# One more scan state in the norm stage, and GpSimd's attention work tied to the ends of scan states

## The chip, the cores and the metric

The kernel runs on one core of one Trainium2 chip. The core has five engines that matter here: PE (TensorE: matrix products and transposes, results in PSUM), VectorE (DVE in the profile), ScalarE (ACT), GpSimd (POOL) and SyncE (SP, which issues DMAs). Each works through its own list of instructions in order and waits on semaphores for the others. The metric is the device time of the whole program in microseconds. It was 2493.61 us at the median of three runs.

## What is computed

Eight sequences of 512 tokens with 128 features go through two layers, all in float32. The first layer adds three things to its input: a branch with a selective scan (Mamba) followed by a filter with several norms and a small network, a mixture of two experts for each sequence, and the input itself. The second layer adds attention (16 heads of 64, rotary positions, causal) and a mixture of two experts for each token. Cut to what matters here:

```python
# Mamba, for each of 16 states n (DELTA, u: 256 channels x 512 tokens)
h[t] = exp(delta[t] * A[n]) * h[t-1] + delta[t] * u[t] * B[t, n]
y[t] += h[t] * C[t, n]
...
y = (y + u * D_skip) * silu(res)          # then the filter: norms, q, k, small network, experts
...
q, k = q * cos + rotate(q) * sin, k * cos + rotate(k) * sin
attn = softmax(causal(q @ k.T) / sqrt(64)) ; out = (attn @ v) @ wo.T + bo
out += experts of each token (2 of 8), on rows sorted by expert
```

## The kernel before

One lap handles one sequence, and there are eight. Three sequences are in work at once: sequence b is in its filter and attention, the scan of the next one (f in the code) runs beside it, and the token experts of the one before (t) are finished. A lap has two stages.

The **norm stage** (`phase_1`) runs the filter of b as 29 steps. Between them stand the token experts of t (three parts for each of 15 row tiles), the start of f (convolution, gates, `DELTA`) and, at the end, the first scan states of f. The order is written out by hand in the list `PHASE_1`; `EARLY_AT` says behind which filter step which part of which early state comes. Step 23 centres the expert layer's norm, steps 24 and 25 take its root and finish it, 26 to 28 do the same for the next layer's norm; step 28 writes the last normalised tile, `XN2`, which everything in the next stage reads.

The **attention stage** (`phase_2`) runs 8 pairs of heads in 32 steps, four query tiles to a pair; PE computes scores two steps ahead, VectorE takes row maxima (L1843), ScalarE exponentials (L1339) and copies (L1347), PE transposes (L1050) and weighs values (L1065). Beside it go the other scan states of f. The list `PIECES` spreads their three parts evenly over the 32 steps.

A scan state on VectorE has three parts: the product `D1 = DU * B` with B's row from PSUM (L1537), the scan `HS` of `DA` and `D1`, both in SBUF (L1542), and the product `HC = HS * C` with C's row from PSUM (L1564). GpSimd then sums it: `Y += HC` (L1967, `front_step`), and after state 15 multiplies by the gate (`front_end`, L1972). `HC` has two buffers, so the product of state n waits for the sum of n-2; the early states share one buffer, which lies where attention's first exponentials go.

GpSimd also has, in the attention stage: the rope of each half pair (`add_rotated`, 16 times: a product with the cosine, L1978, and the addition of the swapped and rotated half, L1981, which SP's DMA brings), eight gathers of expert rows of t by indirect DMA (L1992), their sum (L1997), the weighing of token rows (L2007), and eight scatters of them by indirect DMA (L2017), from which SP then loads the sorted rows `XG`. PE's scores of a pair wait for both its ropes. SP's swap of half m waits for the rope of m-2, and VectorE's rotation (L1837) of half m for the swap of m-1. `PLACE_AT`, `NUMBER_AT` and `KEEP_AT` name the steps in which VectorE writes the small tables of places (casts of 128x8 at L1819 and L1824).

Before the change the ropes stand in the step in which their projection is made, and gathers and scatters stand with a state as `ROWS_WITH` says: GpSimd waits for the end of that state's scan, then moves two tiles of rows, then adds the same state's product. The sums and the ropes themselves wait only for their data.

Ahead of the first lap a **front** runs the first sequence's start and its 16 states alone, with nothing of attention beside it.

Of the kernel before, what the change touches and what calls it, by code (L numbers as in the profile page):

```python
# [39 lines left out]
STATES = 16  # L40
# [4 lines left out]
PAIRS = HEADS // 2  # L45
# [78 lines left out]
def build(nc, xT, weights, vecs, conv_rows, dt_w, a_log, moe, experts,  # L124
          row_biases, cos, sin, identity, causal, row_of, in_u_w, outT):
    ctx = ExitStack()
    with ctx:
# [114 lines left out]
        dve_passed, pool_passed, sp_passed = (ctx.enter_context(nc.semaphore(f"{e}_passed")) for e in ("dve", "pool", "sp"))  # L242
# [27 lines left out]
        scan_d = signal("scan_d", STATES)  # L270
# [129 lines left out]
        PARTS_AFTER = (0,1,2,1,2,1,2,1,2,1,2,1,2,2,2,1,2,1,2,1,1,1,1,2,2,1,2,1,2,1)  # L400
        assert len(PARTS_AFTER) == F_STEPS + 1 and sum(PARTS_AFTER) == len(TOKEN_PARTS) - 2

        EARLY = 2
        EARLY_AT = {23: ((0, 0),), 24: ((0, 1),), 25: ((0, 2), (1, 0)), 26: ((1, 1),), 27: ((1, 2),)}
        PHASE_1 = [("o", 0), ("x", 0), ("t", TOKEN_PARTS[0]), ("t", TOKEN_PARTS[1]), ("f", -1)]
        PHASE_1 += [("t", u) for u in TOKEN_PARTS[2:2 + PARTS_AFTER[0]]]
        part_ = 2 + PARTS_AFTER[0]
# [37 lines left out]
        def read_before(key, of):  # L445

            keys = list(F_USES)
            for k in reversed(keys[:keys.index(key)]):
                if F_USES[k][0] in of and F_USES[k][1] is F_USES[key][1]:
# [7 lines left out]
        STEPS = N_TILES // 2  # L457
        RING = [G[1], G[0], FM, G[4]]
        V_BANK = [G[2], G[3], FM, G[0]]
        PROJECT_AT, OUT_STEP = (2, 3), 1  # L460
        PLACE_AT, NUMBER_AT, KEEP_AT, RETURN_STEP = 2, 9, 19, 12
        ROWS_WITH = {EARLY: (("gather", 0), ("gather", 1)), EARLY + 1: (("gather", 2), ("gather", 3)), EARLY + 2: (("gather", 4), ("gather", 5)),
                     EARLY + 3: (("gather", 6), ("gather", 7)), EARLY + 4: (("weigh", 0), ("add", 0)),
                     EARLY + 5: (("scatter", 0), ("scatter", 1)), EARLY + 6: (("scatter", 2), ("scatter", 3)),
                     EARLY + 7: (("scatter", 4), ("scatter", 5)), EARLY + 8: (("scatter", 6), ("scatter", 7))}
        STORE_AFTER, ROWS_AFTER = 9, 13
        TURN_STEPS = (24, 26, 27, 28)

        FIRST = EARLY + 1
        PIECES = {s_: [] for s_ in range(STEPS)}  # L470
# [24 lines left out]
        guest = {}  # L495
# [1437 lines left out]
        def _(pool):  # L1933
# [91 lines left out]
                    for n in range(EARLY):  # L2025
                        front_step(f, n, True)

            def moved_rows(b, f, t, k):

                if k not in ROWS_WITH:  # L2030
                    return
                if f is not None:

                    pool.wait_ge(scan_d.sem, scan_d.at(f, k + 1))
                    pool.sem_inc(pool_passed, 1)
                for what, i in ROWS_WITH[k]:
                    if what == "gather" and t is not None:
                        gather(t, i)
                    elif what == "add" and t is not None:
                        add_picks(t)  # L2040
                    elif what == "weigh":
                        weigh_rows(b)
                    elif what == "scatter":
                        scatter(b, i)

            def phase_2(b, f, t):
                add_rotated(b, 0)
                add_rotated(b, 1)
                moved_rows(b, f, t, EARLY)
                if f is not None:  # L2050
                    front_step(f, EARLY)
                for s in range(STEPS):
                    key = guest[s][0] if s in guest else (None, None)
                    if key[0] == "proj":
                        add_rotated(b, key[1])
                    for k, part in PIECES[s]:
                        if part == 2:
                            moved_rows(b, f, t, k)
                            if f is not None:
                                front_step(f, k)  # L2060
                if f is not None:
                    front_end(f)

            def front(b):
                front_skip(b)
                front_du(b)
                front_copy(b)
                for n in range(STATES):
                    front_step(b, n)
                front_end(b)  # L2070

# [82 lines left out]
```

## Time and profile before

| | us |
|---|---|
| median of three runs | 2493.61 (2491.66 to 2501.01) |
| the profiled run's own time | 2502.42 |
| its span, first to last instruction | 2500.5 |
| PE busy | 2057.5 (82%) |
| VectorE busy | 1680.5 (67%) |
| ScalarE busy | 1187.7 (47%) |
| GpSimd busy | 951.3 (38%) |
| granted TensorE clock, mean | 0.909 |

The shares are averages over stages with different limits: in the front VectorE works almost alone, in a norm stage GpSimd has little to do, and in an attention stage all engines are in use. A granted clock of 1.00 is 2.4 GHz, one near 0.5 is 1.2 GHz. Rows of the trace name an engine, a line of the code, the tile written and the tiles read; buffer numbers and trailing digits of names are cut, so `D` is `D1`, `XN` is also `XN2`, and `REG` is the large region that many tiles share.

### The profile page before, as it was taken

How to read it: one execution, taken by the hardware profiler on the slowest of the kernel's cores; microseconds unless marked ns; L12 is line 12 of the kernel's file. 1: busy time of each engine (PE TensorE's matmuls, PEld its weight loads, DVE VectorE, ACT ScalarE, POOL GpSimd, SP SyncE). 2: the span in 40 equal slices, each digit the busy share in tenths (PEclk: the TensorE clock that was granted, in tenths of full speed). 3: DMA queues.
4: the chain of work that ended last, by engine and by line, in shares of the span. 5: the costliest groups of instructions: out<-in, count | busy, mean ns of one | idle time of the engine just before them, and what ended most of it. 6: DMA issues, size and time to landing. Idle time of an engine off the chain costs nothing.

```text
span 2500.5 us, 38952 instructions
## 1 busy us (share of the span) xinstructions
PE 2057.5 (82%) x11640; PEld 1430.8 (57%) x11640; DVE 1680.5 (67%) x2937; ACT 1187.7 (47%) x2702; POOL 951.3 (38%) x581
## 2 busy tenths in 40 slices
PE   4147788998899888998889878998889988989985
PEld 1013366665567556665566556665566655666764
DVE  2975678558965798558865788558876588645431
ACT  1214366345643466345653456344663456424631
POOL 0330366106920386106930277104850077203501
PEclk9558789999999999999999989998999998999997
DMA  2000002231123212231113212231123211142233
GB/s 103 0 0 17 17 35 71 91 109 43 57 70 113 69 51 74 90 110 40 61 64 119 68 42 84 67 106 56 43 68 116 85 45 55 65 133 71 71 105 116
DMA packets 82452, 175.06 MB, mean 70 GB/s; under 512 B 11448, under 2 KB 42560, under 8 KB 81984
## 3 DMA queue, kind: packets, MB, share of 16 engines
q1 hardware_dynamic: 78144, 164.05, 19.0%
q0 software_dynamic: 4096, 8.40, 1.1%
q8 instruction: 107, 1.75, 0.3%
q14 instruction: 105, 0.86, 0.1%
HBM read 123.71 MB, written 15.14 MB: 56 GB/s over the span
## 4 chain that ended last, share of the span: by engine, by line
PE 50%; DVE 22%; issue 14%; ACT 6%; POOL 4%; DMA 3%; SPq 1%; DVEq 0%; ACTq 0%; POOLq 0%
PE G L1065 7%; DVE HS L1542 7%; PE G L1050 5%; PE FM L1039 3%; PE FC L1027 3%; PE G L943 3%; PE G L954 3%; PE G L937 3%; ACT REG L1347 2%; DMA MW<-moe 2%; PE G L1082 2%; PE FM L907 2%; DVE maxes L1843 2%; DVE HC L1564 2%; PE FM L749 2%
## 5 line engine op out<-in xcount | busy, mean ns | idle before, releaser
L1542 DVE TENSOR_TENSOR_SCAN HS<-DA,D 128x1024 f32<-128x1024 f32 x128 | 374.8, 2928 | 20.5 <-ACT DA L1224 19.9
L1065 PEld LDWEIGHTS G<-REG 128*128 128x128 f32 x2560 | 350.4, 199 | 60.6 <-issue 50.2
L1065 PE MATMUL G<-REG 128*128 128x64 f32 x2560 | 358.6, 273 | 3.2 <-DVE REG L1855 3.2
L1967 POOL TENSOR_TENSOR Y<-Y,HC 128x1024 f32<-128x1024 f32 x114 | 269.1, 2361 | 181.3 <-DVE HC L1564 180.3
L1050 PE MATMUL G<-ident,REG 128*128 128x128 f32 x1280 | 242.1, 289 | 116.3 <-ACT REG L1347 114.0
L1347 ACT ACTIVATE REG<-G 128x128 f32<-128x128 f32 (+3 forms) x512 | 223.4, 436 | 121.4 <-PE G L1050 117.0
L1978 POOL TENSOR_TENSOR REG<-REG,cos_t 128x512 f32<-128x512 f32 x128 | 170.4, 1331 | 264.2 <-ACT REG L1323 264.1
L1050 PEld LDWEIGHTS G<-ident,REG 128*128 128x128 f32 x1280 | 149.0, 150 | 166.1 <-issue 132.6
L1339 ACT ACTIVATE REG<-G,maxes 128x128 f32<-128x128 f32 (+3 forms) x384 | 195.6, 510 | 81.9 <-DVE maxes L1843 81.9
L1981 POOL TENSOR_TENSOR REG<-REG 128x512 f32<-128x512 f32 x128 | 204.2, 1596 | 57.4 <-DMA REG<-ROT 48.8
L1039 PE MATMUL G<-REG 64*128 64x128 f32 (+3 forms) x768 | 217.8, 481 | 8.4 <-POOL REG L1981 7.4
L1224 ACT ACTIVATE DA<-DELTA,a_neg 128x511 f32<-128x511 f32 x256 | 180.3, 719 | 63.2 <-DVE HS L1542 62.9
L1843 DVE TENSOR_REDUCE maxes<-G 128x1 f32<-128x128 f32 (+3 forms) x384 | 165.2, 457 | 13.2 <-PE G L1042 13.1
L937 PE MATMUL G<-XGT,MW 128*128 128x128 f32 x960 | 143.7, 298 | 29.5 <-DMA MW<-moe 29.5
L937 PEld LDWEIGHTS G<-XGT,MW 128*128 128x128 f32 x960 | 133.6, 210 | 56.3 <-issue 51.0
L1945 POOL TENSOR_SCALAR Y<-US,V_ 128x512 f32<-128x512 f32 x16 | 24.9, 1563 | 355.4 <-ACT US L1198 321.2
L1537 DVE TENSOR_TENSOR D<-DU,FB 128x1024 f32<-128x1024 f32 x114 | 138.2, 1212 | 22.4 <-PE FB L797 19.8
L1287 ACT ACTIVATE YO<-G 128x128 f32<-128x128 f32 x120 | 33.2, 277 | 248.1 <-PE G L954 248.1
L1951 POOL TENSOR_TENSOR DU<-DELTA,US 128x1024 f32<-128x1024 f32 x8 | 18.8, 2352 | 332.5 <-DVE DELTA L1529 332.5
L943 PEld LDWEIGHTS G<-XGT,MW 128*128 128x128 f32 x960 | 129.7, 204 | 24.0 <-issue 24.0
L1323 ACT ACTIVATE REG<-FC,V_ 128x512 f32<-128x512 f32 x112 | 77.0, 688 | 131.9 <-DVE ROT L1837 130.6
L954 PE MATMUL G<-MW,HC 128*128 128x128 f32 x960 | 136.7, 289 | 1.5 <-DVE HC L1719 1.5
(290 smaller groups left out, 4272.4 us busy)
## 6 DMA issues: line engine op xcount, KB each, us to landing
MW<-moe SPq DMA_DIRECT2D x120, 768.0 KB, 4.2
REG<-ROT SPq DMA_DIRECT2D x256, 128.0 KB
EW<-experts SPq DMA_DIRECT2D x16, 514.5 KB, 4.7
XG<-x_rows SPq DMA_DIRECT2D x8, 960.0 KB, 5.4
y_rows<-YO SPq DMA_DIRECT2D x120, 64.0 KB, 1.5
X<-xT SPq DMA_DIRECT2D x8, 256.0 KB, 6.1
W<-weights SPq DMA_DIRECT2D x1, 2048.0 KB, 9.5
REG<-xT SPq DMA_DIRECT2D x8, 256.0 KB, 3.2
```

The lines of the kernel that those rows point to most:

```text
L937: mm = pe.matmul(G[2 * (i % 2)][:, c * P:(c + 1) * P], MW[:, i % SLOTS, c * P:(c + 1) * P], XGT[:, i, :], start=True, stop=True)
L943: mm = pe.matmul(G[2 * (i % 2) + 1][:, c * P:(c + 1) * P], MW[:, i % SLOTS, at:at + P], XGT[:, i, :], start=True, stop=True)
L954: mm = pe.matmul(G[4][:, 0:D], HH[:, i % 4, c * P:(c + 1) * P], MW[:, i % SLOTS, 2 * HID + c * D:2 * HID + (c + 1) * D], start=c == 0, sto ...
L1039: pe.matmul(bank[:, 0:width], QK[lo:lo + DK, j % 2, 0, t * P:(t + 1) * P], QK[lo:lo + DK, j % 2, 1, 0:width], start=True, stop=False)
L1050: mm = pe.transpose(G[2][:, c * P:(c + 1) * P], PR[:, n % 2, c * P:(c + 1) * P], ident[:, :])
L1065: mm = pe.matmul(G[3][:, col:col + DK], PT[:, n % 2, c * P:(c + 1) * P], V[:, c, j * P + h * DK:j * P + (h + 1) * DK], start=c == 0, stop= ...
L1339: act.activation(PR[:, n % 2, 0:width], ring_bank[("score", n)][:, 0:width], ACT.Exp, bias=maxes[:, j % 2, at:at + 1], accum_out=rows[:, j ...
L1347: act.activation(PT[:, n % 2, 0:width], G[2][:, 0:width], ACT.Copy).then_inc(pt_copy.sem, 1)
L1542: dve.tensor_tensor_scan(HS[:, :, :].rearrange("p h s -> p (h s)"), DA[:, n % 2, :, :].rearrange("p h s -> p (h s)"), D1[:, :, :].rearrang ...
L1843: dve.tensor_reduce(maxes[:, j % 2, at:at + 1], ring_bank[("score", n)][:, 0:width], AX.X, ALU.max, negate=True).then_inc(nm_d.sem, 1)
L1967: pool.tensor_tensor(Y[:, :, :], Y[:, :, :], HC_EARLY if early else HC[:, n % 2, :, :], ALU.add).then_inc(y_add.sem, 1)
L1981: pool.tensor_tensor(rotated, rotated, REG[:, 8 + m % 2, :], ALU.add).then_inc(rope_d.sem, 1)
```

## The change

Three states in place of two go into the norm stage, so the attention stage has thirteen in place of fourteen: state 3 at its start and 4 to 15 spread over the steps. `EARLY_AT` now puts a product and a scan behind step 23, and the third state's product with C behind step 28.

`ROWS_WITH` and the ropes' own places go. `BEHIND_SCAN` lists for each state what GpSimd does once that state's scan has ended: first gathers or scatters, then the sum of the state before, then the row work and ropes. The first two ropes stay at the stage's start. In the front, too, GpSimd adds a state only when the scan of the next one has ended. The output tile of t is returned in step 16 in place of 12, and SP stores it behind swap 11 in place of 9.

```diff
-        EARLY = 2
-        EARLY_AT = {23: ((0, 0),), 24: ((0, 1),), 25: ((0, 2), (1, 0)), 26: ((1, 1),), 27: ((1, 2),)}
+        EARLY = 3
+        EARLY_AT = {23: ((0, 0), (0, 1)), 24: ((0, 2), (1, 0)), 25: ((1, 1),), 26: ((1, 2), (2, 0)), 27: ((2, 1),), 28: ((2, 2),)}
...
-        PLACE_AT, NUMBER_AT, KEEP_AT, RETURN_STEP = 2, 9, 19, 12
-        ROWS_WITH = {EARLY: (("gather", 0), ("gather", 1)), EARLY + 1: (("gather", 2), ("gather", 3)), EARLY + 2: (("gather", 4), ("gather", 5)),
-                     EARLY + 3: (("gather", 6), ("gather", 7)), EARLY + 4: (("weigh", 0), ("add", 0)),
-                     EARLY + 5: (("scatter", 0), ("scatter", 1)), EARLY + 6: (("scatter", 2), ("scatter", 3)),
-                     EARLY + 7: (("scatter", 4), ("scatter", 5)), EARLY + 8: (("scatter", 6), ("scatter", 7))}
-        STORE_AFTER, ROWS_AFTER = 9, 13
+        PLACE_AT, NUMBER_AT, KEEP_AT, RETURN_STEP = 2, 9, 19, 16
+        BEHIND_SCAN = {3: (("gather", 0), ("gather", 1)), 4: (("gather", 2), ("gather", 3), ("rope", 2), ("rope", 3)),
+                       5: (("rope", 4), ("rope", 5)), 6: (("rope", 6), ("rope", 7)),
+                       7: (("gather", 4), ("gather", 5), ("gather", 6), ("gather", 7)), 8: (("add", 0), ("rope", 8), ("rope", 9)),
+                       9: (("weigh", 0), ("rope", 10), ("rope", 11)), 10: (("scatter", 0), ("scatter", 1), ("scatter", 2), ("scatter", 3)),
+                       11: (("scatter", 4), ("scatter", 5), ("scatter", 6), ("scatter", 7), ("rope", 12), ("rope", 13)),
+                       12: (("rope", 14), ("rope", 15))}
+        STORE_AFTER, ROWS_AFTER = 11, 13
...
-            def moved_rows(b, f, t, k):
...
+            def behind_scan(b, t, n, kinds):
+
+                for what, i in BEHIND_SCAN.get(n, ()):
+                    if what not in kinds:
+                        continue
+                    if what == "rope":
+                        add_rotated(b, i)
+                    elif what == "gather" and t is not None:
                         gather(t, i)
...
             def phase_2(b, f, t):
                 add_rotated(b, 0)
                 add_rotated(b, 1)
-                moved_rows(b, f, t, EARLY)
+                for n in range(EARLY, STATES):
+                    if f is not None:
+
+                        pool.wait_ge(scan_d.sem, scan_d.at(f, n + 1))
+                        pool.sem_inc(pool_passed, 1)
+                    behind_scan(b, t, n, ("gather", "scatter"))
+                    if f is not None and n > EARLY:
+                        front_step(f, n - 1)
+                    behind_scan(b, t, n, ("add", "weigh", "rope"))
                 if f is not None:
-                    front_step(f, EARLY)
-                for s in range(STEPS):
-                    key = guest[s][0] if s in guest else (None, None)
-                    if key[0] == "proj":
-                        add_rotated(b, key[1])
-                    for k, part in PIECES[s]:
-                        if part == 2:
-                            moved_rows(b, f, t, k)
-                            if f is not None:
-                                front_step(f, k)
+                    front_step(f, STATES - 1)
...
                 for n in range(STATES):
+                    if n + 1 < STATES:
+
+                        pool.wait_ge(scan_d.sem, scan_d.at(b, n + 2))
+                        pool.sem_inc(pool_passed, 1)
                     front_step(b, n)
```

## Rows read from the trace of the kernel before

**Rows 1.** Busy us by stage: attention of laps 4, 5 and 8 (start:end, length, engines, clock).

```profile
1140.00:1297.00 157.00, 133.07 (x838) 91.00 (x838) 129.07 (x174) 98.69 (x259) 114.21 (x67) 0.97 0.16 55
...
1423.00:1586.00 163.00, 136.76 (x834) 93.41 (x835) 129.50 (x174) 98.79 (x259) 111.71 (x67) 0.93 0.16 53
...
2277.00:2408.00 131.00, 121.78 (x815) 86.26 (x814) 55.54 (x132) 85.64 (x232) 59.56 (x51) 1.00 0.19 63
```

**Rows 2.** Single lines over the span: durations in ns (min/median/max), first and last start.

```profile
L1542 DVE TENSOR_TENSOR_SCAN HS<-DA,D x128: 2268/2292/6381, 71.6 to 2153.4; 128x1024 f32<-128x1024 f32 x128
...
L1537 DVE TENSOR_TENSOR D<-DU,FB x114: 1199/1210/1222, 70.3 to 2150.2; 128x1024 f32<-128x1024 f32 x114
...
L1967 POOL TENSOR_TENSOR Y<-Y,HC x114: 2342/2360/2393, 75.3 to 2157.0; 128x1024 f32<-128x1024 f32 x114
...
L1992 POOL DMA_INDIRECT YG<-y_rows,place_kept x56: 940/985/3727, 585.4 to 2320.2; - x56
```

**Rows 3.** Timeline of the front: start, length, engine, line, [idle before <- releaser].

```profile
105.73 3.47 DVE L1542 TENSOR_TENSOR_SCAN HS<-DA,D 128x1024 f32<-128x1024 f32 x1
...
109.24 1.22 DVE L1564 TENSOR_TENSOR HC<-HS,FC 128x1024 f32<-128x1024 f32 x1
...
110.60 2.35 POOL L1967 TENSOR_TENSOR Y<-Y,HC 128x1024 f32<-128x1024 f32 x1 [3.54 <-DVE HC L1564]
111.62 3.47 DVE L1542 TENSOR_TENSOR_SCAN HS<-DA,D 128x1024 f32<-128x1024 f32 x1
...
168.54 2.04 PE L810 MATMUL FC<-Y,W 128*128 128x512 f32 x2 [8.58 <-POOL Y L1972]
```

**Rows 4.** Timelines of lap 4's attention stage, several engines, in order of time.

```profile
1148.43 3.27 POOL L1981 TENSOR_TENSOR REG<-REG 128x512 f32<-128x512 f32 x1 [0.65 <-DMA REG<-ROT]
...
1156.69 2.32 DVE L1542 TENSOR_TENSOR_SCAN HS<-DA,D 128x1024 f32<-128x1024 f32 x1 [0.56 <-ACT DA L1224]
...
1168.04 0.49 PE L1039 MATMUL G<-REG 64*128 64x128 f32 x4 [0.81 <-POOL REG L1981]
...
1235.21 3.85 DVE L1824 CAST place_kept<-places 128x8 uint32<-128x8 f32 x1
...
1242.26 6.38 DVE L1542 TENSOR_TENSOR_SCAN HS<-DA,D 128x1024 f32<-128x1024 f32 x1
...
1242.91 2.36 POOL L1967 TENSOR_TENSOR Y<-Y,HC 128x1024 f32<-128x1024 f32 x1
...
1245.22 1.26 POOL L1978 TENSOR_TENSOR REG<-REG,cos_t 128x512 f32<-128x512 f32 x1
...
1246.72 2.98 POOL L1981 TENSOR_TENSOR REG<-REG 128x512 f32<-128x512 f32 x1 [0.23 <-POOL REG L1978]
...
1249.12 0.58 ACT L1339 ACTIVATE REG<-G,maxes 128x384 f32<-128x384 f32 x1 [5.01 <-DVE maxes L1843]
```

**Rows 5.** VectorE's timeline, end of lap 4's norm stage, 1116 to 1145 us.

```profile
1118.24 0.69 DVE L1453 TENSOR_TENSOR REG<-REG,FB 128x512 f32<-128x512 f32 x1 [1.89 <-PE FB L710]
...
1131.84 2.94 DVE L1542 TENSOR_TENSOR_SCAN HS<-DA,D 128x1024 f32<-128x1024 f32 x1
...
1139.47 0.69 DVE L1702 TENSOR_TENSOR XN<-REG,FB 128x512 f32<-128x512 f32 x1
1141.37 0.75 DVE L1837 SCALAR_TENSOR_TENSOR ROT<-G,V_,sin_t 128x512 f32<-128x512 f32 x1 [1.22 <-PE G L1027]
```

**Rows 6.** VectorE's timeline, lap 5's attention stage, two scans.

```profile
1454.43 4.87 DVE L1542 TENSOR_TENSOR_SCAN HS<-DA,D 128x1024 f32<-128x1024 f32 x1
...
1478.21 5.55 DVE L1542 TENSOR_TENSOR_SCAN HS<-DA,D 128x1024 f32<-128x1024 f32 x1
```

**Rows 7.** Short stretches of laps 4 and 5: start:end, length, PE to GpSimd busy, clock.

```profile
1251.00:1255.00 4.00, 3.61 (x14) 2.27 (x12) 3.11 (x4) 3.53 (x9) 2.12 (x1) 0.57 0.00 0
...
1442.00:1449.00 7.00, 5.01 (x12) 2.42 (x12) 5.12 (x9) 3.16 (x8) 3.54 (x3) 0.54 0.15 56
```

**Rows 8.** Row maxima of lap 4's attention stage: durations, first and last start.

```profile
L1843 DVE TENSOR_REDUCE maxes<-FM x16: 399/542/692, 1154.3 to 1282.2; 128x1 f32<-128x256 f32 x8, 128x1 f32<-128x512 f32 x8
```

## Prediction before the run

> **What bounds the kernel now.** I read the busy time by stage first. An attention stage that carries a scan lasts 157 us in lap 4 and 163 us in lap 5; the last one, which carries none, lasts 131 us [rows 1]. So 14 scan states add 26 to 32 us to a stage whose PE is busy 133 of 157 us: PE leads, and VectorE holds it up in places. To see where, I took the lines' durations. A scan takes 2.29 us at the median and 6.38 at worst, while the product in front of it, which takes one operand from PSUM, stays within 1.20 to 1.22 us whatever GpSimd does, and GpSimd's sum stays near 2.36 [rows 2]. Something stretches the scan alone. The timeline of the front says what: GpSimd's sum starts at 110.60 and lasts 2.35, the scan starts at 111.62 and lasts 3.47, so it ends 2.14 us behind the sum's end, near its plain 2.29 [rows 3]. A scan, which has both operands in SBUF, stands still while GpSimd works. It also goes the other way: a rope addition at 1148.43 took 3.27 us, where a rope product of the same size takes 1.26 at 1245.22 [rows 4].
>
> In the norm stage's tail the reader is to see that VectorE is idle for 1.89 us in front of 1118.24 and next at 1141.37: from the centring of the expert layer's norm to the end of the stage it is the path [rows 5]. In the attention stage one event stands out: the scan at 1242.26 waits behind a sum and a rope product that follow each other without a gap, gets in at the 0.23 us pause before 1246.72, and ScalarE sits 5.01 us until the maxima behind that scan come [rows 4].
>
> **The front.** Each sum is moved behind the end of the next scan. From a scan's end to the next one's start there are the product with C and the product with B: 111.62 less (105.73 + 3.47, the scan one period of 5.89 earlier), 2.42 us. The sum starts 0.14 us after what it waits for (109.24 + 1.22 to 110.60) and lasts 2.35, so it ends 2.49 to 2.65 behind the scan, the upper end for the added wait and semaphore step. The next scan is held 0.07 to 0.23 instead of 1.18 (3.47 - 2.29). Of 16 scans 15 gain 0.95 to 1.11: 14.3 to 16.7, taken 15.8. At the end a sum, a sum and the gate stand behind the last scan (7.1) in place of a product, a sum and the gate (5.9), and PE waits for that gate [rows 3]: 1.2 back. Net -14.6, bounds -13 to -15.5.
>
> **The norm stage's tail, 7 times.** The third state's product and scan go ahead of the last normalised tile: 1.21 + 2.29 less two overlaps of 0.08 is +3.4, on a VectorE without idle time [rows 5]. Its product with C comes behind that tile and takes the 1.22 us that VectorE idles at 1141.37 for PE: nothing, and 1.2 if PE came sooner. Collisions: today's second scan takes 2.94, 0.65 too long, because of state 0's sum. Now state 0's sum has a product and the norm's end beside it, state 1's sum a product and the small steps of a root. Those small steps read SBUF alone, and such a one, a cast of 128x8, took 3.85 us beside GpSimd [rows 4]. A sum ends 2.5 behind its product; 1.9 and 1.3 of that are covered by work with a PSUM operand, so +0.6 and +1.2. Together 3.4 - 0.65 + 1.8 = +4.5, bounds +2.7 (no new collision) and +6 (each waits a whole sum). ScalarE's two exponentials, PE's two row products and their waits lie beside this work; uncovered they would cost about 1.5. Seven laps: +31. GpSimd's third sum now ends about 2 us later and stands ahead of the first rope; the rope's second half waits for the swap's DMA anyway, so nothing, at most 1.
>
> **The attention stage, 7 times.** *One state fewer.* Bounds 0 (PE alone sets the pace) and 4.6 (all of its VectorE time). The nearest rows are the stages with and without scan: 26 us for 14 states, 1.8 each [rows 1]. I take -1.8.
>
> *Stalls that go.* GpSimd's groups now start behind a scan's end. The scan at 1242.26 loses its 4.1 us, all on the path by the 5.01 [rows 4]. The cast of 3.85 us meets ropes, sums and scatters today; in the new order the scatters behind scan 10 end before it. Bounds 0 and 3.6, since VectorE's next steps partly wait for a swap: -2. In lap 5 two more scans take 4.87 and 5.55 us, 2.6 and 3.3 too long [rows 6].
>
> The Trainium skill (SBUF — State Buffer, section SBUF: two separate sides) says that VectorE and GpSimd share a pair of ports as a lock, which whoever starts first holds for its whole instruction. The rows show worse: at 1242.26 the scan let two whole GpSimd instructions of 2.36 and 1.26 us pass. By the page's rule a collision costs at most 2.4, the -4.1 would be -2.4, and the whole forecast some 10 us less of a gain; the rows have decided against that here, so it gets no chance of its own.
>
> *The clock.* From 1251 to 1255 the granted clock was 0.57, its 1.2 GHz level, right behind that scan, which had kept ScalarE and so PE waiting; a stretch of some 3.4 us at half speed costs 1.7: -1.7. Lap 5 has such a stretch at 1442 to 1449 (0.54) which lap 4 lacks [rows 7], and 6 us more of stage. Whether it stays cannot be read; for laps 5 to 7, which I take to be alike, I take back half, -3 each.
>
> *Waits that come.* On GpSimd's queue everything behind the new wait is held: the sums, the gathers and scatters, and the ropes. PE's scores wait for ropes; the product with C waits for the sum two states back; the swap of pair half m waits for the rope of m-2, and VectorE's next rotation for that swap. Steps last 4.26 us ((1282.2 - 1154.3) / 30) [rows 8]; states now lie two or three steps apart, 8.5 or 12.8 us, 6.2 or 10.5 without the scan. A gather costs 0.98 [rows 2] plus some 0.3, a sum 2.4, a rope 2.7. Groups: behind scan 4, which stands where state 3's stands today and ends at 1159.0 (1156.69 + 2.32), two gathers, a sum and ropes 2 and 3, 10.4 us, so 1169.4; today PE gets that rope at 1168.04, having waited 0.81 for it [rows 4]: +1.3. Behind scan 11 four scatters, a sum, ropes 12 and 13: 13 us in a gap of 10.5, and PE needs them three steps on, 12.8: bounds 0 and 3, taken +1. Groups 6, 9 and 12 (7.8, 9.9, 7.8) overrun 6.2 and can each hold a scan for up to a rope half or two, 2.5: one of them on the path at 0.9. Scatters come some 2 us later, the load of sorted rows behind them too; the turning of those rows is in step 24, over 10 us on, so nothing. The output's store and return move by four steps and two pairs behind an attention that does not read them: nothing.
>
> Laps 2 to 4: -1.8 - 4.1 - 2 - 1.7 + 3.2 = -6.4, with the tail -1.9. Laps 5 to 7: -4.9. Lap 1, which has no gathers and no row here, is taken at half of laps 2 to 4: -1. Sum: -14.6 - 1 - 5.7 - 14.7 = -36, from the profiled run's 2502.4 (a span of 2500.5 and 1.9 around it) to 2466.4. The median of the runs is 8.8 lower, as if some 1.5 fewer laps were of lap 5's kind (6 each); half of that would have been won back, so the median loses 4.4 less: 2493.6 - 36 + 4.4 = 2462.
>
> **The rivals.** *Only the front* (PE sets the attention stage, which gives back no more than the tail's 4.5): 2493.6 - 14.6 = 2479. For it: PE is busy 133 of 157 us; against it: the 5.01 us. *More* (VectorE's stalls count in full: -4.6, -4.1, -3.6 and -1.7 less 2 of new waits, -12 a stage against +4.5, and laps 5 to 7 lose their 6): -14.6 - 5 - 22 - 40, some 82 less: 2412. For it: lap 5's two long scans cost all they lasted. *Slower*: the ropes at the end of a scan's group come too late for PE. Ropes 13 and 3 late by 2.5 and 2 beyond today, and after each a stretch at half clock like 1442 to 1449 (3.4 each): 11.3 against the 9.6 won, 1.7 lost with the tail's 4.5: 7 x 6.2 - 14.6 = +29, 2522. It decides from the point where a stage wins under 2.4 us net; below 0.5 the kernel is slower by over 0.5%. *The groups overrun and the collisions only move*: the scans keep their mean, which gives about the same as only the front.
>
> **How the numbers follow.** Forecast 0.48, only the front with its twin 0.20, more 0.19, slower 0.13. Half a per cent (12.5 us) is about what a measurement of this kernel can tell from no change: the limits are 2481 and 2506. Only the front lies across the lower one, half each; of slower a tenth stays within: faster 0.77, same 0.11, slower 0.12. The forecast's own range is 2440 to 2480. Leaving out the fast half of more and most of slower gives 2412 to 2497.
>
> **What would show it.** Front scans near 2.4 us at a period near 4.8. VectorE without idle time in the tail, which is 4.5 us longer. Attention stages near 151, no scan over 4 us, the cast near 0.2. PE idle before scores on ropes of over 1 us twice a lap at most. Wrong would be: attention stages above 155, long waits of PE for ropes, or new stretches at 1.2 GHz behind the tail.

## The result, and the profile after

The kernel after takes 2547.72 us at the median of four runs (2543.43 to 2549.37), the kernel before 2492.64 beside it: a ratio of 1.022, with an interval of 1.0173 to 1.0268. It is slower by 55 us where I forecast 32 less. The profiled executions show 2545.6 against 2500.5 us, 45 more. The line numbers of the kernel after quoted here are three higher than those of the same code before.

What was meant to go did go. Rows by source line of the kernel after (minimum, median and maximum in ns) answer to [rows 2], with the cast of [rows 4] and the rope:

```profile
L1545 DVE TENSOR_TENSOR_SCAN HS<-DA,D x128: 2268/2291/3780, 72.3 to 2198.6; 128x1024 f32<-128x1024 f32 x128
...
L1970 POOL TENSOR_TENSOR Y<-Y,HC x107: 2338/2355/2379, 79.6 to 2203.5; 128x1024 f32<-128x1024 f32 x107
...
L1827 DVE CAST place_kept<-places x8: 160/162/2405, 373.7 to 2403.0; 128x8 uint32<-128x8 f32 x8
...
L1984 POOL TENSOR_TENSOR REG<-REG x128: 1259/1268/3341, 281.8 to 2422.6; 128x512 f32<-128x512 f32 x128
```

No scan takes over 3.78 us (6.38 before), and the cast is down to 0.16 at the median. In the front, two rows of the timeline show scans of 2.33 us (3.47 in [rows 3]) at a period of 4.75 (5.89 there):

```profile
105.49 2.33 DVE L1545 TENSOR_TENSOR_SCAN HS<-DA,D 128x1024 f32<-128x1024 f32 x1
...
110.24 2.33 DVE L1545 TENSOR_TENSOR_SCAN HS<-DA,D 128x1024 f32<-128x1024 f32 x1
```

Yet the attention stages got longer. Busy time by stage of the kernel after, laps 4, 6 and 8, in the columns of [rows 1]:

```profile
1163.40:1328.20 164.80, 142.87 (x834) 97.73 (x835) 115.52 (x173) 97.24 (x256) 101.92 (x66) 0.90 0.16 52
1757.00:1914.90 157.90, 133.94 (x834) 90.91 (x835) 117.24 (x172) 96.73 (x256) 101.95 (x66) 0.96 0.16 55
2321.70:2453.10 131.40, 122.06 (x819) 86.70 (x817) 55.69 (x133) 85.42 (x232) 59.21 (x51) 1.00 0.19 64
```

Lap 4 has 164.8 us in place of 157. VectorE is busy for 13.6 us less, PE for 9.8 us more with four products fewer, and the granted clock is 0.90 in place of 0.97. Lap 6, at 0.96, has 157.9. In the stretches of lap 4 that answer to [rows 7], the clock is at its 1.2 GHz level and PE is busy nearly without a break, so that there it is the others that wait; the last row is the full-clock stretch between two of them:

```profile
1183.80:1187.20 3.40, 3.40 (x10) 2.24 (x12) 2.20 (x4) 1.61 (x6) 3.17 (x2) 0.50 0.37 116
1194.10:1207.70 13.60, 12.25 (x48) 8.29 (x47) 8.09 (x13) 5.13 (x16) 7.32 (x5) 0.50 0.10 39
1218.00:1228.20 10.20, 10.20 (x43) 6.92 (x42) 5.77 (x8) 4.33 (x13) 3.80 (x3) 0.50 0.07 27
1207.80:1217.90 10.10, 8.00 (x58) 5.86 (x58) 6.99 (x8) 6.96 (x19) 3.62 (x2) 1.00 0.08 28
```

PE's waits in the same stage (line, what it waited for, us in total, times, longest), first of the kernel before, then of after, say that it idles about as long as it did, for other reasons:

```profile
PE G L1050 <- ACT REG L1347: 16.4, 20, 3.4
PE FB L797 <- DVE HC L1564: 4.5, 5, 2.4
PE G L1039 <- POOL REG L1981: 1.6, 2, 0.8
```

```profile
PE G L1053 <- ACT REG L1350: 10.4, 15, 3.1
PE G L1042 <- POOL REG L1984: 7.7, 4, 4.1
PE FC L1077 <- DVE X L1728: 1.9, 1, 1.9
...
PE FB L800 <- DVE HC L1567: 0.6, 2, 0.4
```

The waits for ScalarE's copies and for the products with C fell by 9.9 us, those for ropes and for L1728 rose by 8. VectorE now waits longer for PE: ahead of its row maxima it stands idle for scores (lap 4, before and after):

```profile
DVE maxes L1843 <- PE FM L1042: 4.1, 5, 0.9
```

```profile
DVE maxes L1846 <- PE FM L1045: 15.0, 13, 2.2
```

**An account of a stage.** For the seven attention stages that carry a scan, the last row of the view by stage (sum of the lengths, then busy times) is, before and after:

```profile
sum 1128.10, PE 956.07 PEld 651.13 DVE 902.18 ACT 688.82 POOL 771.56; mean PE 136.58 PEld 93.02 DVE 128.88 ACT 98.40 POOL 110.22
```

```profile
sum 1146.20, PE 989.29 PEld 673.25 DVE 816.75 ACT 678.97 POOL 701.25; mean PE 141.33 PEld 96.18 DVE 116.68 ACT 97.00 POOL 100.18
```

Length less PE's busy time is PE's idle time: 172 us before, 157 after. The time at half clock, summed from the trace's record of the granted clock, is 134 before and 220 after. Subtract half of that from PE's busy time, and what is left is 124.4 to 128.7 us in each of the 28 such stages of before, after and the two half changes below. So a stage lasts as long as PE's work at full clock, plus PE's idle time, plus up to half of its time at half clock. Half is the upper end: from lap 4 of before to lap 4 of order_only, 37.6 us more at half clock go with 15.2 us more of PE's busy time. This is bookkeeping, which says where the time lies; what a higher clock gives back, the runs with filling below have to show. VectorE's 85 us less of work appear in it only as 15 us less of idle time.

### The profile page after: what moved, and what is told of

Its sections match the earlier page's. It is cut to its first block, busy times and chain, and to the rows that moved or that the text cites. A ratio compares the mean times of both kernels' runs of the same rounds, so it can differ in the third digit from the quotient of the medians.

```text
span 2545.6 us, 39019 instructions
## 1 busy us (share of the span) xinstructions
PE 2109.8 (83%) x11640; PEld 1469.5 (58%) x11640; DVE 1605.9 (63%) x2937; ACT 1186.4 (47%) x2702; POOL 891.8 (35%) x581
## 4 chain that ended last, share of the span: by engine, by line
PE 50%; DVE 19%; issue 13%; POOL 6%; ACT 6%; DMA 4%; SPq 1%; DVEq 0%; ACTq 0%; POOLq 0%
PE G L1068 7%; PE G L1053 4%; DVE HS L1545 4%; PE FM L1042 3%; PE G L946 3%; PE G L957 3%; PE FC L1030 3%; PE G L940 2%; DMA MW<-moe 2%; PE G L1085 2%; PE FM L910 2%; PE G L1042 2%; ACT REG L1350 2%; POOL Y L1970 2%; POOL REG L1984 2%
## 5 line engine op out<-in xcount | busy, mean ns | idle before, releaser
L1068 PEld LDWEIGHTS G<-REG 128*128 128x128 f32 x2560 | 366.5, 207 | 58.6 <-issue 51.8
L1068 PE MATMUL G<-REG 128*128 128x64 f32 x2560 | 374.4, 281 | 0.0
L1970 POOL TENSOR_TENSOR Y<-Y,HC 128x1024 f32<-128x1024 f32 x107 | 252.1, 2356 | 281.3 <-DVE HS L1545 280.1
L1053 PE MATMUL G<-ident,REG 128*128 128x128 f32 x1280 | 252.0, 298 | 80.3 <-ACT REG L1350 76.4
L1545 DVE TENSOR_TENSOR_SCAN HS<-DA,D 128x1024 f32<-128x1024 f32 x128 | 307.1, 2399 | 18.0 <-ACT DA L1227 14.7
L1053 PEld LDWEIGHTS G<-ident,REG 128*128 128x128 f32 x1280 | 157.0, 156 | 132.2 <-issue 118.4
L940 PEld LDWEIGHTS G<-XGT,MW 128*128 128x128 f32 x960 | 128.0, 202 | 58.7 <-issue 51.4
L1840 DVE SCALAR_TENSOR_TENSOR ROT<-FC,V_,sin_t 128x512 f32<-128x512 f32 x112 | 83.4, 745 | 102.7 <-PE FC L1030 86.0
L957 PEld LDWEIGHTS G<-MW,HC 128*128 128x128 f32 x960 | 139.6, 220 | 14.5 <-issue 13.8
L957 PE MATMUL G<-MW,HC 128*128 128x128 f32 x960 | 147.2, 304 | 0.8 <-DVE HC L1722 0.8
L1846 DVE TENSOR_REDUCE maxes<-FM 128x1 f32<-128x256 f32 (+1 forms) x128 | 71.2, 556 | 118.8 <-PE FM L1045 118.6
```

Of the source, the lines that this page charges most:

```text
L940: mm = pe.matmul(G[2 * (i % 2)][:, c * P:(c + 1) * P], MW[:, i % SLOTS, c * P:(c + 1) * P], XGT[:, i, :], start=True, stop=True)
L957: mm = pe.matmul(G[4][:, 0:D], HH[:, i % 4, c * P:(c + 1) * P], MW[:, i % SLOTS, 2 * HID + c * D:2 * HID + (c + 1) * D], start=c == 0, sto ...
L1053: mm = pe.transpose(G[2][:, c * P:(c + 1) * P], PR[:, n % 2, c * P:(c + 1) * P], ident[:, :])
L1068: mm = pe.matmul(G[3][:, col:col + DK], PT[:, n % 2, c * P:(c + 1) * P], V[:, c, j * P + h * DK:j * P + (h + 1) * DK], start=c == 0, stop= ...
L1545: dve.tensor_tensor_scan(HS[:, :, :].rearrange("p h s -> p (h s)"), DA[:, n % 2, :, :].rearrange("p h s -> p (h s)"), D1[:, :, :].rearrang ...
L1846: dve.tensor_reduce(maxes[:, j % 2, at:at + 1], ring_bank[("score", n)][:, 0:width], AX.X, ALU.max, negate=True).then_inc(nm_d.sem, 1)
```

## The experiments

Ratios are against the kernel before on the same chip. The groups of runs were taken on different chips, on which the kernel before had medians of 2491.7 to 2504.1 us, so between groups the ratios tell more than the medians. "Seven stages" are the attention stages of laps 1 to 7 of the profiled execution: their sum, PE's idle time and the half-clock time in them, in us.

| kernel | median | ratio | seven stages | idle | half clock |
|---|---|---|---|---|---|
| before | 2492.6 | 1 | 1128 | 172 | 134 |
| after | 2547.7 | 1.0220 [1.0173, 1.0268] | 1146 | 157 | 220 |
| front_only | 2474.6 | 0.9922 [0.9879, 0.9965] | 1128 | 173 | 134 |
| third_state_only | 2559.8 | 1.0248 [1.0178, 1.0318] | 1145 | 161 | 195 |
| order_only | 2539.1 | 1.0174 [1.0101, 1.0246] | 1182 | 157 | 301 |
| ropes_first | 2590.0 | 1.0375 [1.0308, 1.0442] | 1191 | 190 | 259 |
| after_filled | 2563.0 | 1.0274 [1.0181, 1.0367] | 1149 | 138 | 123 |
| order_filled | 2550.0 | 1.0206 [1.0091, 1.0321] | 1182 | 128 | 189 |
| front_filled | 2497.1 | 0.9991 [0.9954, 1.0027] | 1121 | 114 | 91 |
| third_filled | 2566.3 | 1.0279 [1.0186, 1.0371] | 1138 | 124 | 116 |
| order_placed | 2523.6 | 1.0055 [1.0021, 1.0088] | 1167 | 154 | 187 |
| after_placed | 2539.0 | 1.0131 [1.0082, 1.0181] | 1135 | 142 | 118 |
| front_placed | 2537.7 | 1.0144 [1.0088, 1.0200] | 1168 | 169 | 158 |
| front_delay | 2502.2 | 1.0013 [0.9987, 1.0039] | 1130 | 171 | 143 |
| order_hidden | 2480.6 | 0.9916 [0.9881, 0.9952] | 1108 | 125 | 87 |
| after_hidden | 2538.0 | 1.0167 [1.0105, 1.0229] | 1136 | 133 | 136 |
| front_hidden | 2472.4 | 0.9922 [0.9889, 0.9955] | 1108 | 129 | 74 |
| after_rope6 | 2572.8 | 1.0323 [1.0258, 1.0388] | 1166 | 162 | 252 |
| order_lean | 2468.3 | 0.9867 [0.9818, 0.9915] | 1102 | 132 | 87 |
| after_lean | 2539.1 | 1.0143 [1.0091, 1.0195] | 1135 | 156 | 154 |

**The parts, one by one.** front_only is the kernel before with the front's wait:

```diff
                 for n in range(STATES):
+                    if n + 1 < STATES:
+                        pool.wait_ge(scan_d.sem, scan_d.at(b, n + 2))
+                        pool.sem_inc(pool_passed, 1)
                     front_step(b, n)
```

third_state_only is the kernel before with the two lines `EARLY` and `EARLY_AT` of the change. order_only is the kernel after with those two lines of before, and each key of `BEHIND_SCAN` one lower; it has the front's wait. ropes_first is the kernel after with the ropes of each group ahead of its gathers, scatters and sum:

```diff
+                    behind_scan(b, t, n, ("rope",))
                     behind_scan(b, t, n, ("gather", "scatter"))
                     if f is not None and n > EARLY:
                         front_step(f, n - 1)
-                    behind_scan(b, t, n, ("add", "weigh", "rope"))
+                    behind_scan(b, t, n, ("add", "weigh"))
```

> The kernel before with the wait of the front's sums alone. Both theories: the front's 16 scans fall from 3.47 to 2.3 us, its period from 5.89 to 4.74, some 16 us; the laps stay as before (norm stages 126 us, attention stages 157 or 163). About 15 us below the kernel before, ratio 0.994. If the laps move as well, both theories lack something.

> The kernel before with three early states and nothing else of the change. Theory ropes (the loss comes from PE's waits for ropes that stand late in a scan's group): norm stages 6 us longer (132), attention stages 3 to 6 us shorter since no rope is moved, in all 0 to +20 us, ratio 1.000 to 1.008; PE's waits for ropes stay near 8 us in all. Theory third state (the longer tail lets TensorE's clock fall, and the attention stage pays): norm stages 132 us, attention stages 163 to 165 us with the granted clock near 0.5 for some 27 us at 20 to 65 us into the stage, in all +50 to +70 us, ratio 1.02 to 1.03.

> The changed kernel with two early states, the list of GpSimd's work one state lower so that it lies in about the same steps. Theory ropes: norm stages 126 us again, attention stages still 162 to 168 us with PE waiting 5 to 9 us a lap for ropes; with the front's 15 us the kernel is within 0 to +25 us of the one before, ratio 1.00 to 1.01. Theory third state: attention stages of 150 to 155 us, 30 to 60 us below the kernel before, ratio 0.976 to 0.988.

> The changed kernel with the ropes ahead of gathers, scatters and sums behind each scan's end. Theory ropes: PE's waits for ropes fall from 57 to under 20 us in all, attention stages from 165 to 157 or below, the kernel 40 to 60 us below the changed one (2490 to 2505). Theory third state: PE's waits fall too, but attention stages stay at 162 or more with the same half-clock stretches; at most 15 us below the changed one.

The front won: 0.9922, and its attention stages kept the lengths of before. Both other parts lose alone. third_state_only came out within the range that its theory "third state" gave for the run, with stages of 158 to 168 us. order_only and ropes_first lie above the ranges of both theories. With ropes_first PE's waits for ropes nearly went (7.5 us over the whole run, 57.0 in the kernel after), and the kernel was slower still: the idle time came back as a wait for ScalarE's copies, 20.8 us in lap 4's stage, 6.4 at the longest. So the kernel is not made faster by having the ropes first; what the late ropes cost by themselves this run does not show. order_only is slow without them. PE's waits in lap 4's stage, first of ropes_first, then of order_only:

```profile
PE G L1053 <- ACT REG L1350: 20.8, 17, 6.4
```

```profile
PE G L1053 <- ACT REG L1350: 13.4, 14, 3.1
...
PE G L1042 <- POOL REG L1984: 1.2, 2, 0.8
```

order_only is the plainest case. Its lap 4, in the columns of [rows 1]:

```profile
1145.00:1315.10 170.10, 148.35 (x838) 100.64 (x837) 117.88 (x173) 99.37 (x259) 101.95 (x67) 0.86 0.15 51
```

VectorE's work is 11 us less than in [rows 1], PE idles 21.7 us in place of 24, and the stage is 13 us longer, at a clock of 0.86. What half the clock does shows in two pairs of products of the same shape, before and behind the fall at 1164.2, in PE's timeline of order_only:

```profile
1159.54 1.02 PE L1030 MATMUL FC<-XN,W 128*128 128x512 f32 x2
...
1165.58 0.66 PE L1053 MATMUL G<-ident,REG 128*128 128x128 f32 x2 [3.11 <-ACT REG L1350]
1166.03 1.91 PE L1030 MATMUL FC<-XN,W 128*128 128x512 f32 x2
```

**Filling PE's idle pieces, first try.** The theory was now that PE's idle pieces let its clock fall, and that the half-clock time is the cost. Three products that nobody reads were put into each turn (`turn`, the transposes of one score tile), into PSUM columns that the transposes overwrite:

```diff
-                pe.wait_ge(p_exp.sem, p_exp.at(b, n + 1))
                 if n:
                     pe.wait_ge(pt_copy.sem, pt_copy.at(b, n))
+                    for _ in range(3):
+                        pe.matmul(G[2][:, 0:P], ident_bf[:, :], causal_bf[:, :], start=True, stop=True)
+                pe.wait_ge(p_exp.sem, p_exp.at(b, n + 1))
```

> The kernel after, with three extra TensorE products (128 columns each) at the head of each turn of the attention stage, where TensorE otherwise idles until the exponentials are there; they write a part of a PSUM tile that the turn's own transposes overwrite, so the results are the same and only TensorE's idle pieces are filled. Theory 'clock' (the waits are as cheap as forecast, but TensorE's new idle pieces let its granted clock fall to 1.2 GHz, and the half-clock time of 34 to 38 us in a 164.8 us stage takes the gain): half-clock time falls below 15 us a stage, the stage to 150 to 157 us, the run by 40 to 70 us, to some 2,490. Rival 'waits' (the waits for ropes and scans set the length, and the clock only follows): the half-clock stretches shrink, the stages stay above 162 us, and the run stays within 15 us of the kernel after's 2,548. If the filler is itself on the path that sets the end, the stage is up to 10 us longer.

> The same three filling products in the kernel with two states in the tail and GpSimd's work behind the scans (2,539 without them). Theory 'clock': half-clock time falls from 34 to 48 us a stage to below 15, the stages from 166 to 170 us to 150 to 157, the run to 2,420 to 2,450, below both kernels. Rival 'waits': stages above 162, the run within 15 us of 2,539.

> The same three filling products in the kernel before with the front's wait alone (2,475 without them), where an attention stage has 10.2 or 23.9 us at half clock. Theory 'clock': the stages with 23.9 us (163.5 us long) come down to some 157 us or less, those with 10.2 little; the run falls by 0 to 30 us, less than in the two kernels above. Rival 'waits': no change, or up to 10 us a stage longer for the filling itself.

> The same three filling products in the kernel before with three states in the tail alone (2,560 without them; half-clock time 10 to 45 us a stage). Theory 'clock': half-clock time below 15 us a stage, stages 150 to 157 us, the run 2,490 to 2,520; what is left above the kernel before is the longer norm stage, 6 us times 7. Rival 'waits': within 15 us of 2,560.

Half-clock time fell in all four, by 32 to 44%, and no run got shorter. By their sizes the runs bear out the rival, but they do not decide: the filling was paid. Lap 8's stage, which carries no scan and ran at full clock, grew from 131 to 141 us, of which only 3.4 us are at half clock. The reason is in the waits above: PE waits in a turn not for the exponentials, as I had put it, but for ScalarE's copy of the turn before (L1347 in the kernel before), and the filling stood behind that wait.

**Second try, and a delay.** The three "placed" kernels have the same filling at the turns alone where the trace showed PE idle, with `FILL.get(n, 0)` in place of 3; after_placed also has some ahead of three waits for ropes. It still stood behind the copies. front_delay makes the norm stage's tail longer and leaves the attention stage alone:

```diff
+                    for k in range(2):
+                        dve.tensor_reduce(idle[:, k:k + 1], nx.centred, AX.X, ALU.max)
                     dve.tensor_tensor(XN2[:, :], nx.centred, F_BANK["spread_n"][:, :], ALU.mult).then_inc(xn2_d.sem, 1)
```

> The kernel with two states in the tail and GpSimd's work behind the scans (2,539), with filling products of TensorE only at the six turns of an attention stage where its trace shows TensorE idle for 0.8 to 3.1 us (80 products of 128 columns a stage; results unchanged). The account so far: a stage's length is TensorE's own work at full clock (124 to 128 us) plus its idle time (21 to 26) plus half of the time at half clock. Theory 'clock': the filling is hidden, half-clock time falls from 34 to 48 us a stage to 10 to 24, the stage from 166 to 170 us to 152 to 160, the run to 2,430 to 2,490. Rival 'waits': the stage's length stays within 3 us of 166 to 170, the run within 15 us of 2,539. Rival 'lattice' (where the clock falls depends on where a stage starts, not on how much TensorE idles): half-clock time changes in no set direction, and the run with it, by up to 40 us either way.

> The kernel after (2,548) with filling products at three turns (48) and ahead of three waits for ropes (50) where its trace shows TensorE idle for 1.3 to 4.1 us. Theory 'clock': half-clock time falls from 34 to 38 us a stage to 10 to 24, the stage from 164.8 us to 153 to 159, the run to 2,470 to 2,510. Rival 'waits': the run within 15 us of 2,548. Rival 'lattice': up to 40 us either way.

> The kernel before with the front's wait alone (2,475), with filling products at six turns (82) where its trace shows TensorE idle for 0.9 to 3.4 us. Theory 'clock': half-clock time of 10.2 or 23.9 us a stage falls to 7 to 10, the stages to 154 to 157, the run by 5 to 30 us. Rival 'waits': within 10 us of 2,475. Rival 'lattice': up to 40 us either way.

> The kernel before with the front's wait alone (2,475), with two row maxima over 512 columns that nobody reads ahead of the norm stage's last product on VectorE: some 1.2 us more on the path of each of eight norm stages, and nothing of the attention stage touched. If the attention stage's length were set by its own waits alone, the run is 9 to 11 us longer and the attention stages stay 157.0 or 163.5 us long. Theory 'lattice' (the time at half clock in a stage depends on how the stage lies, which the longer tail of the change shifts as this does): the attention stages change by 3 us or more, either way, with their half-clock time, TensorE's idle time staying at 21 to 26 us; the run then differs from 2,485 by 20 us or more.

All three placed kernels missed the range of the theory "clock". order_placed and after_placed gained 1.2 and 0.9 per cent by their ratios, front_placed lost 2.2 per cent on front_only: paid filling and a clock that moved either way, and no decision. In front_delay no attention stage kept its length: 157.0 and 163.5 became 162.2 in four laps and 164.4 and 155.7 in one each, with half-clock time of 20.5, 27.3 and 10.2 us. But their sum stayed (1130 against 1128). By the ratios the run is some 23 us above front_only, where a mere delay was to make 9 to 11; the profiled executions differ by 14 us, with 2 of them in the seven stages, and the runs of front_only spread over 29. A delay ahead of the stage moves the half-clock stretches; that it makes the attention stages slower as a whole is not shown.

**Third try, inside the waits.** Now the filling goes ahead of PE's waits, into columns of the bank `G[3]`, which only PE touches then and which the turn's own values overwrite:

```diff
+            def fill(n, count):
+                t = tile_of(n)[1]
+                for _ in range(count):
+                    pe.matmul(G[3][:, t * P:(t + 1) * P], ident_bf[:, :], causal_bf[:, :], start=True, stop=True)
...
             def turn(b, n):
                 t = tile_of(n)[1]
+                fill(n, TURN_FILL.get(n, 0))
                 pe.wait_ge(p_exp.sem, p_exp.at(b, n + 1))
...
                     if f is not None:
+                        fill(2 * s, STEP_FILL.get(s, 0))
                         for n, part in PICKS_AT[s]:
```

In order_hidden the counts are {3: 28, 7: 12, 23: 8, 37: 6, 39: 12, 47: 22} by turn and {9: 22, 14: 6} by step. after_rope6 is the kernel after with ropes 12 and 13 in group 10 of `BEHIND_SCAN` in place of 11.

> The kernel with two states in the tail and GpSimd's work behind the scans (2,539), with filling products put ahead of TensorE's waits, into columns that the turn's own values overwrite, at six turns and two steps of an attention stage where its trace shows TensorE idle for 0.8 to 3.1 us (116 products of 128 columns, 6.4 us at full clock; results unchanged). Theory 'clock': the filling takes the place of idle time and half-clock time falls from 34 to 48 us a stage to 10 to 24, so that the stages fall from 166 to 170 us to 152 to 160, the run to 2,430 to 2,490. Rival 'waits': half-clock time falls and the idle time grows in its place; stages 164 to 170, the run within 15 us of 2,539.

> The kernel after (2,548), with filling products ahead of TensorE's waits at four turns (60) and ahead of three waits for ropes (60). Theory 'clock': half-clock time falls from 34 to 38 us a stage to 10 to 20, the stage from 164.8 us to 152 to 158, the run to 2,460 to 2,505. Rival 'waits': the stage 162 to 165, the run within 15 us of 2,548.

> The kernel before with the front's wait alone (2,475), with filling products ahead of TensorE's waits at six turns (87) and two steps (28). Theory 'clock': the stages of 163.5 us with 23.9 us at half clock become like those of 157.0, or shorter: the run falls by 10 to 35 us, below every kernel so far. Rival 'waits': within 10 us of 2,475.

> The kernel after (2,548) with the two ropes of the seventh pair (numbers 12 and 13) at the end of the group of the tenth state in place of the eleventh, some 11 us earlier; the largest of TensorE's new waits (4.1 us of the 7.7 us a stage) goes. Theory 'ropes': the stages are 3 to 5 us shorter, the run by 20 to 35 us. Theory 'clock': TensorE's idle time falls by up to 4 us a stage, but half-clock time decides: the run goes either way by up to 40 us. Rival 'covered' (another wait takes its place at once): the stages within 1.5 us of 164.8 and the run within 10 us.

order_hidden decides for that kernel. Same order, same waits, 116 useless products more, and the run falls from 2539 to 2481 (ratio 1.0174 to 0.9916); half-clock time falls from 301 to 87 us, the seven stages from 1182 to 1108. front_hidden no longer has stages of 163.5 us (156 to 162 in laps 2 to 7), but against before it measures as front_only does (0.9922). Its profiled seven stages are 20 us shorter, yet front_only's profiled run was 13 us above its own median; so a gain from this filling is not shown. after_hidden missed its forecast: half-clock time fell by 84 us and the run by only 10, with overlapping intervals, since PE's own work grew by 7.8 us a stage. after_rope6 took PE's wait of 4.1 us away, and the run became 25 us longer: in lap 4 a wait of 5.0 us for a copy took its place, and half-clock time rose to 252 us.

**Fewer products.** order_lean has {3: 28, 39: 12, 47: 22} and {9: 22}, after_lean only {3: 28, 15: 16}.

> The kernel with two states in the tail and GpSimd's work behind the scans (2,539; 2,481 with 116 filling products a stage), with 84 of these products, at three turns and one step. Theory 'clock': the half-clock time stays at 7 to 17 us a stage and 1.8 us less of TensorE's time is paid: 2,460 to 2,485. If the products left out were needed to hold the clock: 2,490 to 2,530.

> The kernel after (2,548; 2,538 with 120 filling products a stage), with 44 products at two turns alone, ahead of the idle pieces of 3.1 and 2.0 us behind which its half-clock stretches of 3.4 and 10.2 us begin. Theory 'clock': half-clock time 14 to 24 us a stage, stages 157 to 160, the run 2,495 to 2,520. Rival 'waits' (in the kernel after the waits for ropes and for the third state's work hold the stage whatever the clock does): the run stays above 2,535.

order_lean has the lowest median here, 2468 us. It is below both kernels and, by the ratios, 3.1 per cent below order_only. Its interval overlaps those of front_only and front_hidden, so it is not shown that the new order with filling beats the front's wait alone. It idles on the same causes as order_only, for copies in shorter pieces, for ropes in longer ones (longest 2.8 us in place of 0.8). PE's waits in lap 4:

```profile
PE G L1060 <- ACT REG L1358: 8.7, 17, 1.5
...
PE G L1043 <- POOL REG L1992: 3.6, 2, 2.8
```

Lap 4 by stage, and the turn that in order_only stood idle for 3.11 us:

```profile
1124.40:1280.90 156.50, 137.74 (x920) 95.79 (x921) 120.10 (x175) 98.75 (x258) 107.96 (x67) 0.97 0.17 55
```

```profile
1141.84 1.67 PE L1051 MATMUL G<-causal_bf,ident_bf 128*128 128x128 bf16 x27
1145.02 0.41 PE L1060 MATMUL G<-ident,REG 128*128 128x128 f32 x2 [1.52 <-ACT REG L1358]
1145.27 1.02 PE L1031 MATMUL FC<-XN,W 128*128 128x512 f32 x2
```

(Lines stand further down in this kernel: L1051 is the filling, L1060 is L1050 of before, L1358 is L1347.) The pair of products behind the wait takes 1.02 us again. after_lean measures 2539, about as after_hidden, and misses its forecast: its stages in laps 3 to 7 came down to some 161 us with 17 to 24 at half clock, PE still waits 8 to 10 us a stage for ropes, and its norm stages are as long as in the kernel after. There the clock is a part of the loss, not the whole.

## Why the prediction was wrong

The profiled executions differ by +45 us where my sum said -36. By its terms:

**The front** was right. From the first scan to the first `XN2` the kernel after takes 199.6 us and before 209.5; with the tail's 6.0 taken out, that is -15.9, in front_only -13.7. Forecast: -14.6.

**The norm stage's tail** was too small: 126.4 to 132.4 us in lap 4, +6.0 where I had +4.5. VectorE's timeline of the kernel after, answering to [rows 5], has all the pieces:

```profile
1140.67 2.29 DVE L1545 TENSOR_TENSOR_SCAN HS<-DA,D 128x1024 f32<-128x1024 f32 x1 [1.50 <-ACT DA L1227]
...
1148.01 0.88 DVE L1469 TENSOR_SCALAR REG<-REG,V_ 128x512 f32<-128x512 f32 x1
...
1156.18 1.23 DVE L1443 TENSOR_SCALAR stats<-stats 128x4 int32<-128x4 int32 x1
...
1162.75 0.66 DVE L1705 TENSOR_TENSOR XN<-REG,FB 128x512 f32<-128x512 f32 x1
```

The step held by a sum took 1.06 too long (forecast 1.2), the affine step 0.4 (0.6), no scan was stretched. What I had costed at nothing, with 1.5 if the cover was gone, is the 1.50 us in the first row: state 0's scan waits for ScalarE's exponentials, now that its product stands with it behind step 23. Seven tails: +42 in place of +31.5.

**The attention stage** is where the sign turned: +18 us over seven laps where my terms gave -53. Of that, my two clock terms made -20 (-1.7 in laps 2 to 4, -4.7 in laps 5 to 7, half of the first in lap 1). Measured were 85 us more at half clock. They cost between 33 us, by which PE's busy time grew with no more products, and 43, half of them. That is 53 to 63 of the 81 us between forecast and result, and it is the step that failed: I read the stretches at 1.2 GHz as traces of the stalls that the change removes, and let them go with the stalls. The rest of the stage gave -15 to -25 where I had -33, of which PE's idle time is -15. Inside that, waits for ropes rose from 1.6 to 7.7 us in lap 4 where I allowed 3.2 for all new waits, and ropes 12 and 13, which I took at 1 us, cost 4.14 in one piece:

```profile
1285.93 0.56 PE L1042 MATMUL G<-REG 64*128 64x128 f32 x4 [4.14 <-POOL REG L1984]
```

So all three signs that I had named for "wrong" are there: stages above 155, long waits for ropes, new stretches at 1.2 GHz. My rival "slower" named late ropes, each with a stretch at half clock behind it. Two stretches of lap 4 do stand behind such waits: the one of 13.6 us from 1194.1, and one at 1286 behind the 4.14. The first wait in PE's timeline:

```profile
1192.69 0.49 PE L1042 MATMUL G<-REG 64*128 64x128 f32 x4 [1.36 <-POOL REG L1984]
```

But ropes_first and after_rope6 show that taking these waits away in these two ways does not pay, and order_only has the most half-clock time with only 1.2 us of them in lap 4.

Two of my readings of the kernel before need mending. A half-clock stretch is not only the shadow of one stall, and there were more of them than I counted: 10.2 us in lap 4, where I priced 3.4, and 23.9 in lap 5. One that I left out, in lap 4 of before:

```profile
1193.00:1200.00 7.00, 6.18 (x25) 4.45 (x25) 7.00 (x7) 3.84 (x10) 6.53 (x6) 0.53 0.07 19
```

Laps 4 and 5 of before differ by 13.7 us of half clock and by 6.4 us of length, 4.5 of them in PE's busy time. By the Trainium skill (TensorE: Matmul & The Clock Gate, section HAM oscillation — how this bites in real kernels) throttled time costs half of itself, which would be 6.9 us here, an estimate; the trace comes near it with its 6.4. That VectorE holds PE up in places was true, but what PE gets back from 12 us less of VectorE's work a stage is 2 us.

**What stays open.** Why the new order draws more half-clock time, though PE idles less in sum. The same idle piece, some 20 us into lap 4's stage, has no fall behind it in front_only and has one in order_only. PE's timeline and the stretch by stage, first of front_only:

```profile
1161.08 0.41 PE L1050 MATMUL G<-ident,REG 128*128 128x128 f32 x2 [3.12 <-ACT REG L1347]
```

```profile
1159.60:1166.40 6.80, 4.75 (x27) 2.94 (x28) 6.73 (x12) 4.56 (x12) 3.81 (x3) 1.00 0.19 72
```

and of order_only, whose piece of 3.11 us is shown above:

```profile
1164.20:1171.00 6.80, 5.42 (x15) 2.80 (x16) 3.62 (x9) 3.16 (x8) 5.95 (x5) 0.50 0.29 96
```

No run here tells what sets these two apart. Nor is it the length of the piece alone: the stretch of 13.6 us in the kernel after starts behind a piece of 1.36 us. front_delay fits the reading that it depends on when in time the piece falls; it does not settle it. Nor was the third state tried in a kernel whose ropes and clock were both mended, so whether it could pay beside its 42 us of tails stays open too.

## What to carry to other kernels

Where TensorE sets a stage's length, write the stage as its work at full clock, its idle time and up to half of its half-clock time, and cost a change in these three terms: work taken off another engine counts only as far as it shortens TensorE's idle time. Half-clock time is a term of its own, which can move by more than the stalls that a change removes, so its range belongs into the forecast with both signs. Idle pieces of 1 to 3 us that can't be scheduled away may be worth filling with products that nobody reads, ahead of the wait and not behind it: 84 of them a stage made one order faster by 3.1 per cent. In the two other kernels filled in this way a clear gain is not shown.

## What was unexpected of the hardware

The same stage, with the same instructions in the same order, took 157.0 or 163.5 us in different laps of one execution, with 10.2 or 23.9 us of it at 1.2 GHz; two idle row maxima in another stage changed both lengths. A pair of TensorE products of 1.02 us at full clock took 1.91 at half. In one order useless products gave back more than twice what they took: in order_lean 84 a stage, some 5.2 us by the row of 27 that took 1.67, made the seven stages 11.5 us shorter on the mean, with 31 us less of each at half clock.
